# Reordered head and gram blocks split around a selection, in an embedding-interaction kernel

**Profile.** How to read it: one execution, slowest core, us unless ns; L and a number is a source line. 1 busy time by engine, 2 the same in 40 slices (tenths; PEclk the granted TensorE clock), 3 DMA queues, 4 the chain that set the end, 5 groups by cost and what they waited for, 6 DMA issues and landing times.

```text
span 371.6 us, 14646 instructions
## 1 busy us (share of the span) xinstructions
PE 329.5 (89%) x6352; PEld 307.6 (83%) x6352; DVE 268.4 (72%) x783; ACT 183.2 (49%) x295; POOL 247.2 (67%) x264
## 2 busy tenths in 40 slices
PE   0476779988999999999999999998999999996775
PEld 0465669877899989998999989997999899995775
DVE  2699997997996669695968679675969678712231
ACT  2145646474436544464456444563546444652414
POOL 6777777777777777777777777777777777710000
PEclk9999999999999999999999999999999999996999
DMA  7978643466324542273326432563128332421020
GB/s 198 254 198 197 193 136 110 138 190 180 105 80 160 160 113 64 94 229 86 90 72 215 115 102 75 153 177 109 55 72 249 80 102 73 156 54 58 17 69 0
DMA packets 34057, 46.26 MB, mean 124 GB/s; under 512 B 20360, under 2 KB 23560, under 8 KB 33993
## 3 DMA queue, kind: packets, MB, share of 16 engines
q1 hardware_dynamic: 25034, 28.44, 25.8%
q0 software_dynamic: 8192, 16.79, 17.2%
q10 hardware_dynamic: 767, 0.09, 0.2%
HBM read 38.21 MB, written 7.09 MB: 122 GB/s over the span
## 4 chain that ended last, share of the span: by engine, by line
PE 73%; DVE 15%; DMA 4%; issue 3%; ACT 3%; SPq 0%; ACTq 0%; DVEq 0%
PE select_ps L645 34%; PE gram_ps L674 12%; DVE onehot L517 11%; PE mlp_ps L689 9%; PE turn_ps L660 7%; PE mlp_ps L701 5%; DMA ids_sb<-in_ids_cols 3%; PE mlp_ps L691 3%; DVE tab_lo L492 2%; ACT xt L392 1%; PE gram_ps L783 1%; PE mlp_ps L708 1%; ACT xt L381 1%; ACT tab_hi L362 1%; PE select_ps L772 1%
## 5 line engine op out<-in xcount | busy, mean ns | idle before, releaser
L353 POOL DMA_INDIRECT rows_sb<-in_tbl,idx x256 | 246.4, 962 | 79.3 <-issue 76.2
L517 DVE TENSOR_SCALAR onehot<-ids_sb,row_ids_f 125x256 fp32r<-125x256 int32 x640 | 198.9, 382 | 14.6 <-DMA ids_sb<-in_ids_cols 10.3
L645 PE MATMUL select_ps<-onehot,tab_hi 125*128 125x256 f32 x640 | 166.9, 297 | 25.6 <-DVE tab_lo L492 14.1
L645 PE MATMUL select_ps<-onehot,tab_lo 125*128 125x256 f32 x640 | 159.1, 285 | 0.0
L645 PEld LDWEIGHTS select_ps<-onehot,tab_hi 125*128 125x128 f32 x640 | 123.4, 193 | 31.6 <-issue 27.4
L645 PEld LDWEIGHTS select_ps<-onehot,tab_lo 125*128 125x128 f32 x640 | 123.8, 193 | 0.0
L392 ACT COPY xt<-turn_ps 128x512 f32<-128x512 f32 (+1 forms) x80 | 86.8, 1085 | 28.9 <-PE turn_ps L660 27.2
L381 ACT COPY xt<-select_ps 128x256 f32<-128x256 f32 x50 | 34.1, 683 | 63.1 <-PE select_ps L645 56.3
L674 PE MATMUL gram_ps<-xt 128*27 128x27 f32 x4096 | 56.4, 193 | 8.7 <-issue 6.0
L674 PEld LDWEIGHTS gram_ps<-xt 128*27 128x27 f32 x4096 | 45.9, 104 | 20.8 <-issue 12.7
L529 DVE COPY gram_sb<-gram_ps 128x432 f32<-128x432 f32 x32 | 19.3, 604 | 47.1 <-PE gram_ps L674 47.1
(11 more groups left out here) (82 smaller groups left out, 263.8 us busy)
## 6 DMA issues: line engine op xcount, KB each, us to landing
ids_sb<-in_ids_cols SPq DMA_DIRECT2D x24, 384.0 KB
z_dram<-gram_sb SPq DMA_DIRECT2D x7, 864.0 KB, 3.7
rows_sb<-in_tbl,idx POOLq DMA_INDIRECT x256
xt<-in_tbl SPq DMA_DIRECT2D x8, 448.0 KB
late<-z_dram SPq DMA_DIRECT2D x84, 26.0 KB
rows_sb<-in_dense SPq DMA_DIRECT2D x16, 64.0 KB, 3.7
ids_sb<-in_ids_cols SPq DMA_DIRECT2D x8, 128.0 KB
late<-in_w SPq DMA_DIRECT2D x4, 256.0 KB
```

The source lines that it names most:

```text
L353: gp.indirect_dma_start(out=rows_sb[:, h % 2, f, :], out_offset=None, in_=gathered_tables[f - 1], in_offset=bass.IndirectOffsetOnAxis(ap=i ...
L517: ins = dve.tensor_scalar(onehot[:, (c0 + c) % RING, :], ids_sb[0:VP, n % 2, k % IDS_PART, :], row_ids_f[:, int(k == NS - 1), r:r + 1], No ...
L645: mm = pe.matmul(select_ps[:, s % 2, 0:COLS], tab[:, VAT[k] + r, :], onehot[:, (c0 + c) % RING, :], start=(r == 0 and tab is tab_hi), stop ...
```

**Timings so far.**

| what | value |
|---|---|
| median of three runs | 372.94 us (370.26 to 374.62) |
| profiled execution | 373.39 us, span 371.6 us |
| TensorE matmul busy | 329.5 us, 89% of the span |
| VectorE busy | 268.4 us, 72% |
| ScalarE busy | 183.2 us, 49% |
| GpSimd busy | 247.2 us, 67%; its last gather starts at 326.4 us |
| TensorE busy from 110 to 130 us | 19.97 of 20 us |
| VectorE busy from 20 to 30 us | 10.00 of 10 us |
| granted TensorE clock from 340 to 350 us | 0.80 of full speed |

**Task.**

```python
e = jnp.stack([tbl_0[ids[:, 0]], ..., tbl_25[ids[:, 25]]], axis=1)
combined = jnp.concatenate([dense[:, None, :], e], axis=1)        # 2048 x 27 x 128
inter = jnp.einsum('bfd,bgd->bfg', combined, combined)[:, iu, ju]  # pairs above the diagonal
h = jnp.concatenate([dense, inter, dense], axis=1)
h = jnp.maximum(h @ W_top1 + b_top1, 0.0)   # 607 -> 512
h = jnp.maximum(h @ W_top2 + b_top2, 0.0)   # 512 -> 256
y = h @ W_top3                              # 256 -> 1
```

**Change tried.** In the head, the ids of the first tables are the first load of SyncE's queue, and ScalarE's queue issues the load of the gather indices. ScalarE makes four high parts before its first copy, and then one more after each copied selection. VectorE makes one table's one-hots, then its low part, where it made two tables' one-hots first. In the later turns the second gram block of a turn's first half is split: one piece before the selection of the next turn's table 1, one after it. The first two pieces of layer 1 move from tables 4 and 5 to tables 1 and 4, the grams of the second half trade places with neighbours, and VectorE splits z at the end of a turn instead of after the fourth one-hots of the next. In the last turn, layer 1 pieces are put between gram pieces and turned rows.

```diff
@@ -284,13 +284,12 @@
                     for j in range(NJ):
                         sp.dma_start(out_last[i, j:j + 1], y_sb[j * QUAD:j * QUAD + 1, :]).then_inc(y_out, DMA)
 
-            sp.dma_start(idx[:, :, :], idx_in_order).then_inc(idx_in, DMA)
+            load_ids(0, 0)
             load_table(0)
-            load_ids(0, 0)
             load_table(1)
             load_dense(0)
+            load_table(2)
             load_ids(0, 1)
-            load_table(2)
             load_table(3)
             load_dense(1)
             for k in range(4, NS):
@@ -414,19 +413,21 @@
 
             def turn(i):
                 for k in range(NS):
-                    if i == 0 and k + 1 < NS:
-                        split_hi(k + 1)
                     copy_selected(i, k)
+                    if i == 0 and k + STAGES < NS:
+                        split_hi(k + STAGES)
                     if i and k in (1, 2):
                         copy_turned(2 * i - 1, k + 2)
                     if i == 1 and k in (1, 2, 3, 5, 6, 8):
                         weight_hi((1, 2, 3, 5, 6, 8).index(k))
-                    if k == 4:
-                        copy_turned(2 * i, 0)
-                    if i >= 2 and 4 <= k < 8:
+                    if i >= 2 and k == 1:
+                        layer1(i - 2, 0)
+                    if i >= 2 and k in (6, 7):
                         layer1(i - 2, k - 4)
-                    if 5 <= k < 9:
+                    if 4 <= k < 9:
                         copy_turned(2 * i, k - 4)
+                    if i >= 2 and k == 4:
+                        layer1(i - 2, 1)
                 if i >= 2:
                     layer2(i - 2, 0)
                 copy_turned(2 * i + 1, 0)
@@ -435,13 +436,15 @@
                 copy_turned(2 * i + 1, 1)
                 if i >= 2:
                     result(i - 2)
-                if i < LAST:
-                    copy_turned(2 * i + 1, 2)
-                else:
-                    for u in range(C1):
-                        layer1(i - 1, u)
-                        if u < 3:
-                            copy_turned(2 * i + 1, u + 2)
+                if i == LAST:
+                    layer1(i - 1, 0)
+                copy_turned(2 * i + 1, 2)
+                if i == LAST:
+                    layer1(i - 1, 1)
+                    copy_turned(2 * i + 1, 3)
+                    layer1(i - 1, 2)
+                    layer1(i - 1, 3)
+                    copy_turned(2 * i + 1, 4)
                     for c in range(C2):
                         layer2(i - 1, c)
                     result(i - 1)
@@ -473,7 +476,9 @@
                 act.wait_ge(y_out, LAST * NJ * DMA)
                 act.copy(y_sb[:, :], mlp_ps[:, 1, 0:QT]).then_inc(last_copied, 1)
 
-            split_hi(0)
+            act.dma_start(idx[:, :, :], idx_in_order).then_inc(idx_in, DMA)
+            for k in range(STAGES):
+                split_hi(k)
             turn(0)
             act.wait_ge(small_in, 3 * DMA)
             for i in range(1, TURNS):
@@ -565,9 +570,9 @@
                                   ).then_inc(h1_lo_ready, 1)
 
             def first_turn():
-                make_onehot(0, 0)
-                make_onehot(0, 1)
                 for k in range(NS):
+                    if k < 2:
+                        make_onehot(0, k)
                     split_lo(k)
                     if k >= 2:
                         make_onehot(0, k)
@@ -578,18 +583,15 @@
                 else:
                     make_onehot(i, 2)
                     copy_gram(2 * i - 2, 1)
-                    make_onehot(i, 3)
-                    if i >= 2:
-                        split_z(i - 2)
-                    for k in range(4, NS):
-                        if i == 1:
+                    for k in range(3, NS):
+                        if i == 1 and k >= 4:
                             weight(k - 4)
                         make_onehot(i, k)
+                        if i >= 2 and k in (3, 6, 8, 9):
+                            split_h1(i - 2, (3, 6, 8, 9).index(k))
                         if k == 5:
                             copy_gram(2 * i - 1, 0)
-                        if i >= 2 and k in (6, 7, 8, 9):
-                            split_h1(i - 2, k - 6)
-                        if k == 7:
+                        if k == 8:
                             copy_gram(2 * i - 1, 1)
                     if i == 1:
                         weight(6)
@@ -599,6 +601,8 @@
                     make_onehot(i + 1, 1)
                 copy_gram(2 * i, 0)
                 split_x(2 * i + 1)
+                if i:
+                    split_z(i - 1)
 
             def weight(n):
                 if n == ZC:
@@ -614,9 +618,9 @@
             dve.wait_ge(row_ids_f_ready, 2)
             for i in range(TURNS):
                 turn(i)
+            split_h1(LAST - 1, 0)
             copy_gram(2 * LAST, 1)
-            split_z(LAST - 1)
-            for u in range(C1):
+            for u in range(1, C1):
                 split_h1(LAST - 1, u)
             copy_gram(2 * LAST + 1, 0)
             copy_gram(2 * LAST + 1, 1)
@@ -715,26 +719,31 @@
                 result_tiles((U - 1) % 2).then_inc(mlp_ready, 1)
 
             def turn(i):
-                if i:
-                    grams(2 * i - 2, 1, 0)
-                    grams(2 * i - 2, 1, 1)
-                else:
+                if i == 0:
                     select(0, 0)
                 for k in range(1, NS):
+                    if i and k == 1:
+                        grams(2 * i - 2, 1, 0)
                     select(i, k)
+                    if i and k == 1:
+                        grams(2 * i - 2, 1, 1)
                     if i and k in (1, 2):
                         turn_rows(2 * i - 1, k + 2)
-                    if i and 3 <= k < 7:
-                        grams(2 * i - 1, (k - 3) // 2, (k - 3) % 2)
-                    if k == 4:
-                        turn_rows(2 * i, 0)
-                    if i == 2 and k == 4:
+                    if i == 2 and k == 1:
                         pe.wait_ge(lo_ready, JOBS)
                         pe.wait_ge(small_in, 3 * DMA)
-                    if i >= 2 and 4 <= k < 8:
+                    if i >= 2 and k == 1:
+                        layer1(i - 2, 0)
+                    if i and k == 3:
+                        grams(2 * i - 1, 0, 0)
+                    if i >= 2 and k in (6, 7):
                         layer1(i - 2, k - 4)
-                    if 5 <= k < 9:
+                    if 4 <= k < 9:
                         turn_rows(2 * i, k - 4)
+                    if i and 4 <= k < 7:
+                        grams(2 * i - 1, (k - 3) // 2, (k - 3) % 2)
+                    if i >= 2 and k == 4:
+                        layer1(i - 2, 1)
                 if i >= 2:
                     layer2(i - 2, 0)
                 grams(2 * i, 0, 0)
@@ -749,12 +758,15 @@
                     select(i + 1, 0)
                     turn_rows(2 * i + 1, 2)
                 else:
+                    layer1(i - 1, 0)
                     grams(2 * i, 1, 0)
+                    turn_rows(2 * i + 1, 2)
+                    layer1(i - 1, 1)
                     grams(2 * i, 1, 1)
-                    for u in range(C1):
-                        layer1(i - 1, u)
-                        if u < 3:
-                            turn_rows(2 * i + 1, u + 2)
+                    turn_rows(2 * i + 1, 3)
+                    layer1(i - 1, 2)
+                    layer1(i - 1, 3)
+                    turn_rows(2 * i + 1, 4)
 
             def last_dense():
                 pe.wait_ge(x_split, TURNS * 4)
```

**Forecast.** VectorE was taken to bound the head and TensorE the rest; about 4.5 us from the head, 2.5 from split gram blocks and 1 from the last seam made about 8 us of gain: 365 us, range 359.5 to 371.

**Outcome.** Run time went down by 1.5%.

The changed kernel takes 367.21 us (median of four executions, 364.05 to 368.66) against 372.56 us before: ratio 0.985, 95% interval 0.9801 to 0.9899, a gain of 5.4 us that may be 3.8 to 7.4 (372.56 times one minus the interval's ends). The profiled execution is the fastest of the four, 364.05 us; the profiled one of before, at 373.39 us, is not. So the two traces, 9.3 us apart in span, differ by more than the medians do.

What follows compares the result with a forecast made beforehand.

Steps and rivals of the forecast that it cites:

- The head: Gain before the later turns, where VectorE bounds: 2.7 + 4.5 - 1, with another 1.5 lost to turn 1, about 4.5 us.
- an earlier start: In the head, ids loaded first let VectorE's first one-hots start near 5 us instead of 7.74: 2.7 us gained.
- the idle: In the head, four early high parts remove VectorE's 4.46 us wait for ScalarE's third high part: counted as 4.5 us gained.
- the wait for table 0: In the head, VectorE's first low part now waits for table 0: about 1 us deducted.
- 1.5 us were to be lost in turn 1: In turn 1, VectorE is still nearly full, so 1.5 us of the head's gain is lost there.
- The split of the gram block around a selection: In gram blocks after the head, a selection between the two pieces may give back 2.5 us of TensorE's lost time.
- the sum of 8: Total gain claimed for the whole kernel, head and later turns together: about 8 us.
- a dense layer piece ahead of it and z split earlier: At the last seam, a dense layer piece before the block and z split before the copy that delayed it: 1 us gained.
- The gathers were not to bite: GpSimd's gathers run without pause but end near 327 us, well before their rows are turned: no cost expected.
- The way to slower: At turn ends, if z's write and read take 17 us, VectorE blocks, 2 us in six turns: 377 us; over 1% slower 0.08.

**Why the prediction was right, and where its terms were off.**

The prediction was 365 us, 8 us of gain, and faster by over 1% with a chance of 0.74; measured were 367.2 us and 5.4 us, within the range of 359.5 to 371. **The main cause is that VectorE, which sets the pace of the head, no longer stands idle there.** It waited 4.46 us for the third table's high part, because ScalarE made that only after the first selection's copy; with four high parts made ahead and the ids loaded first, VectorE's first copy of a gram block comes at 49.09 us instead of 54.93. The head's reordering alone made the kernel 1.05% faster (ratio 0.9895), about 3.9 us; the reordering of the later turns alone 0.5% (ratio 0.995), about 1.9 us. Below, the lead is how much earlier VectorE makes the same copy than in the kernel before.

- *The head was put at 4.5 us: 2.7 from an earlier start, 4.5 from the idle, less 1 for the wait for table 0 and less 1.5 given back in turn 1.* Right in mechanism; the start was too high, and so were the deductions. The start came 1.44 us earlier (7.74 to 6.30), the wait for table 0 was 0.44, and the lead at the end of the head 5.84 us. With ScalarE's order alone changed, the idle fell to 0.83 us and the lead was 3.75 us; with the loads alone it was 1.26. At the end of turn 1 the lead was 4.96 us, near the 4.7 that the four parts make, but only because their errors cancel: that is luck. In time the head gave 3.9 us, as part of its lead is lost in later turns.
- *1.5 us were to be lost in turn 1, since VectorE is nearly full there.* The lead fell by 0.88 us, to 4.96. The loss belongs to the later turns' new order: with the head's reordering alone the lead did not fall in turn 1 (5.86 to 6.20), and with the later turns' alone it fell by 1.04. There VectorE's copy of the split gram block waits 1.93 us for TensorE instead of 0.44.
- *The split of the gram block around a selection was to give back 2.5 us.* The gaps in gram blocks fell by 2.5 us, from 6.0 to 3.5, but that the two figures are equal is luck: 1.40 us of it is the gap in the last turn, where no selection stands, and the middle turns gave about 1 us. The later turns' new order as a whole, this term and the next, was put at 3.5 us and gave 1.9 us by itself (0.5 to 3.3): here the sum of 8 was too high.
- *At the last turn's split block, a dense layer piece ahead of it and z split earlier were to give 1 us.* TensorE's longest wait for split z is 2.1 us after, 2.2 before, so that wait did not shrink. What went is the pause of 1.40 us inside the block, and with it the clock held: before, TensorE ran at half clock from 338 to 344 us, after it did not. Two groups of nine layer 1 matmuls, one of three and four turned rows took 5.63 us there (2.29 + 0.64 + 0.85 + 1.85) against 2.96 a little later at full clock, 2.7 us more. The lead grew by 2.5 us in the last turn, and in the whole change with the gather indices put first again by 2.7; with the later turns' order alone, whose clock fell there as well, by 0.75; with the old order of the last turn, in four kernels, by 0.3 to 1.2. So the size of 1 us was about right or too small, and the prediction did not have the clock in it.
- *The gathers were not to bite, as they end near 327 us, well before their rows are turned.* This step failed, though the changed kernel itself did not pay for it in its trace: there TensorE never waits for rows. With the head's reordering alone, and thus a larger lead (7.86 us at the copy before, where the whole change had 3.95), it waited 2.66 us for rows early in turn 4 and then worked at a lower clock, and 5 us of lead were gone. The prediction read the room from the last rows, left out that a faster TensorE uses it up, and missed that the change itself starts the gathers 3.5 us later (6.68 us against 3.19).
- *The way to slower was the split of z blocking VectorE, if write and read of z took 17 us.* In the last turn the copy ends at 313.75 us and the split starts at 327.08 without a wait, so they took 13.3 us at most. VectorE's splits of the z of all turns before the last wait for it twice, 1.9 us in all.

What the terms leave over: without the 2.7 us of clock the two traces are 6.6 us apart (9.3 - 2.7), which lies in the measured interval of 3.8 to 7.4 us. Why the other three executions of the change take 2.4, 4.6 and 3.9 us more than the profiled one is open, as there is no trace of them. Their mean clocks are 0.995, 0.985 and 0.995 against 0.999; if TensorE was busy wherever the clock was low, that is an estimated 1.5, 5.1 and 1.5 us: all of the second difference, and a part of the other two. Whether they wait for gathered rows, as the kernel with the head's reordering alone does, isn't shown; with the indices first the whole change measured 0.9807 against 0.985, and the intervals overlap.

**What to carry to other kernels.**

Where an engine that bounds a stage waits once for a long time, look at whether its feeder stands behind something else in its own list: moving the feeder's work ahead gave most of the head's gain (3.75 of 5.86 us of lead), and cost nothing but buffers that were there. Before counting on a lead, follow it through the later stages to the next producer that runs at a fixed pace: the room there is gone sooner than its last row suggests, and a piece put between two pieces makes whoever waits for the second wait longer. And compare two traces only after asking whether the clock was the same in both, and, where it was not, whether the change itself moved the pauses ahead of its fall.

**What the hardware showed that was not expected.**

- A small load lost its place by leaving its queue. The gather indices were issued at 0.81 us before and after, yet GpSimd's first gather starts at 3.19 us when they are first on SyncE's queue and at 6.68 us when ScalarE's queue issues them beside the ids on SyncE's. The Trainium skill, "DMA: Bandwidth & Descriptors", section "Queues, rings and completion order", says that a DMA engine goes in turn among the queues that have work; the trace agrees in so far as the second queue gave no priority: when the 0.13 MB of indices had landed, at 6.4 us, about 1.2 MB had been moved in all. Whether the turns were even, no run here shows.
- With the head's reordering alone, gathers that start 3.4 us later (6.64 with the indices on ScalarE's queue, 3.26 with them first on SyncE's) came with the fourth table's high part 2.9 us earlier (15.87 against 18.76), with the DMA engines' mean busy share at 1.03 and 1.05 from 10 to 20 us. The place of the index load differs between the two as well, so this is a hint and no proof that, in a head short of DMA time, the start of a background stream is a knob for the foreground.
- A pause of TensorE can cost more than its length: with the head's reordering alone, after 2.66 us of waiting it ran at 0.73, 0.50 and 0.92 of full speed in the next three stretches of 2 us, an estimated 1.7 us of clock lost. But a pause doesn't always do it: 2.06 us in the last turn of the changed kernel left the clock at 1.00, and so did a gap of 2.16 us at 351.73 us of the kernel before. Ahead of the fall in the kernel before there were two pauses, 1.40 and 2.19 us, with 20 small matmuls in 0.35 us between them. The Trainium skill, "TensorE: Matmul & The Clock Gate", Part 1, has the two levels, 1.2 and 2.4 GHz, as set by recent activity; the rows agree.
